# An audio tower on one core: first form products move from GpSimd to VectorE, and three steps change their place in the queues

### What is the reference?

```python
d  = x[t] - x[t-1]                                   # zero at t = 0
e  = d @ W_ve.T + b_ve                               # 32 -> 128 features
h  = 0.5*(ewma(e) + reversed ewma(e)) @ W_lin.T + b_lin
n  = layernorm(h)
q, k = l2norm(n @ Wq), l2norm(n @ Wk);  v = n @ (basis @ vc.T)
s  = (q_h k_h^T) * decay_h**max(j-i-1, 0) for j > i  # 4 heads of 32, looks ahead
h  = h + (s @ v) @ (basis @ oc.T).T * 0.1
h  = h + tril(W2) applied after gelu(tril(W1) applied to layernorm(h) + b1) + b2
```

### What does the change do?

- GpSimd's difference over the early columns now waits for the third `bwd_ok`, the long backward scan, instead of `lo0_ok`.
- The first three forms are no longer taken out by ScalarE and multiplied by GpSimd. VectorE does both in one instruction from PSUM (`quads` on VectorE), between its products of chunk 0 and of chunk 1; the third stands behind the low row of the stack, and the scan of decay powers behind all three. Each form has a bank of its own. ScalarE's table load moves behind the copies of `w1_T` and the stack.
- The centring of W1 goes between the first queries of chunk 0 and those of chunk 1, into a part of a bank that they leave free; its copy comes before that of the stack, and the second form waits for it. The turn of the decay powers goes behind `project_kv(0)`, and ScalarE copies them behind `sums_out(0)`.
- On GpSimd the early low words come first and wait for the decay powers as well; `distance(1)` goes behind the scales, ahead of the late products.
- At the end, `last_sum(3)` stands between the two normed halves.

```diff
@@ -221,7 +221,7 @@
             return k1_ps if i == LAST else a_ps
 
         def form_bank(piece):
-            return (k0_ps[:, 0:2 * C], k0_ps[:, 2 * C:4 * C], k1_ps[:, 0:2 * C],
+            return (k0_ps[:, 0:2 * C], k1_ps[:, 0:2 * C], a_ps[:, 0:2 * C],
                     s0_ps[:, 0:LATE], s1_ps[:, 0:LATE], s0_ps[:, 0:LATE])[piece]
 
         def att_bank(part):
@@ -341,12 +341,11 @@
                                    pattern=[[1, D]], channel_multiplier=-1).then_inc(tril_ok, 1)
             pool.wait_ge(tril_ok, 2)
 
-            pool.wait_ge(lo0_ok, 1)
+            pool.wait_ge(bwd_ok, 3)
             pool.wait_ge(x10_ok, 1)
             pool.tensor_tensor(xd[:, rest], x10[:, 1:LATE + 1], x10[:, rest], ALU.subtract).then_inc(rest_ok, 1)
             pool.wait_ge(rest_ok, 1)
             pool.wait_ge(fwd_ok, 2)
-            pool.wait_ge(bwd_ok, 3)
             pool.tensor_tensor(part_z[:, rest], xd[:, rest], fwd[:, rest], ALU.subtract).then_inc(rest_ok, 1)
             pool.wait_ge(rest_ok, 2)
             pool.tensor_tensor(z[:, rest], part_z[:, rest], bwd[:, rest], ALU.add).then_inc(z_rest, 1)
@@ -356,15 +355,9 @@
 
                 group, a = divmod(piece, 3)
                 t0, t1 = GROUPS[group][0] * C, GROUPS[group][1] * C
-                pool.wait_ge(gz_ok, piece + 1)
-                if group == 0:
-                    pool.wait_ge(z0_ok, 1)
-                    pool.wait_ge(z1_ok, 1)
+                pool.wait_ge(gz_ok, piece - 2)
                 pool.tensor_tensor(quad[:, a, t0:t1], gram_z[piece % 3][:, 0:t1 - t0], z[:, t0:t1], ALU.mult)\
                     .then_inc(late_ok, 1)
-
-            for piece in range(3):
-                quads(piece)
 
             def distance(i):
@@ -399,12 +392,13 @@
                                    b2_row.unsqueeze(1).broadcast_to([C, b1 - b0, D]), ALU.add)\
                     .then_inc(h2b_ok, 1)
 
+            pool.wait_ge(zhi_ok, 1)
+            pool.wait_ge(pow_ok, 1)
+            pool.tensor_tensor(z_lo[:, rest], z[:, rest], z_hi[:, rest].bitcast(F32), ALU.subtract).then_inc(zlo_ok, 1)
+
+
+            pool.wait_ge(scale_ok, 1)
             distance(1)
-            pool.wait_ge(zhi_ok, 1)
-            pool.tensor_tensor(z_lo[:, rest], z[:, rest], z_hi[:, rest].bitcast(F32), ALU.subtract).then_inc(zlo_ok, 1)
-
-
-            pool.wait_ge(scale_ok, 1)
             for piece in range(3, 6):
                 quads(piece)
             add_b2(0)
@@ -547,9 +541,7 @@
 
                 group, a = divmod(piece, 3)
                 n = (GROUPS[group][1] - GROUPS[group][0]) * C
-                act.wait_ge(quad_ps, max(piece + 1, 2))
-                if piece >= 3:
-                    act.wait_ge(late_ok, piece - 2)
+                act.wait_ge(quad_ps, piece + 1)
                 act.activation(gram_z[piece % 3][:, 0:n], form_bank(piece), ACT.Identity,
                                bias=gram_lin[:, a:a + 1]).then_inc(gz_ok, 1)
@@ -563,18 +555,16 @@
                            bias=EPS_LN * ONE * ONE, scale=ONE * ONE / D).then_inc(gramc_ok, 1)
             act.activation(gram_c[0:2 * CH, :], a_ps[0:2 * CH, D:D + 1], ACT.Copy, scale=ONE * ONE)\
                 .then_inc(gramc_ok, 1)
-            act.activation(table_in[:, :], keep[:, 0:1], ACT.Sqrt).then_inc(table_ok, 1)
-            for piece in range(3):
-                gram_out(piece)
+            act.wait_ge(w1_ps, 1)
+            act.activation(w1_T[:, :], k1_ps[:, 3 * D:4 * D], ACT.Copy).then_inc(w1_ok, 1)
             act.wait_ge(stack_ps, 1)
             act.activation(w_stk[:, :], r_ps[0:STK, :], ACT.Copy).then_inc(stkhi_ok, 1)
-            act.wait_ge(keypow_ps, 1)
-            act.wait_ge(w1_ps, 1)
-            act.activation(key_pow[:, :], a_ps[0:C, 0:D], ACT.Copy).then_inc(keypow_ok, 1)
-            act.activation(w1_T[:, :], a_ps[:, D:2 * D], ACT.Copy).then_inc(w1_ok, 1)
+            act.activation(table_in[:, :], keep[:, 0:1], ACT.Sqrt).then_inc(table_ok, 1)
             act.wait_ge(z_rest, 1)
             act.activation(z_hi[:, 0:LATE], z[:, 0:LATE], ACT.Copy).then_inc(zhi_ok, 1)
             sums_out(0)
+            act.wait_ge(keypow_ps, 1)
+            act.activation(key_pow[:, :], a_ps[0:C, 0:D], ACT.Copy).then_inc(keypow_ok, 1)
             roots(0)
             h_out(0)
             gram_out(3)
@@ -831,17 +821,31 @@
                     dve.tensor_scalar(xn[n][:, b, :], h2[n][:, b, :], rstd2[n][:, b:b + 1], None, ALU.mult)\
                         .then_inc(xn5_ok, 1)
 
+            def quads(piece):
+
+                t0, t1 = GROUPS[0][0] * C, GROUPS[0][1] * C
+                dve.wait_ge(quad_ps, piece + 1)
+                dve.wait_ge(gramc_ok, 2)
+                dve.wait_ge(z0_ok, 1)
+                dve.wait_ge(z1_ok, 1)
+                dve.scalar_tensor_tensor(out=quad[:, piece, t0:t1], in0=form_bank(piece),
+                                         scalar=gram_lin[:, piece:piece + 1], in1=z[:, t0:t1],
+                                         op0=ALU.add, op1=ALU.mult).then_inc(quad_ok, 1)
+
             for h in range(H):
                 decay(h)
             dve.wait_ge(bwd_ok, 2)
             backward(0, LATE, keep[:, 1:LATE + 1], bwd[:, LATE:LATE + 1])
             for h in range(H):
                 probs(0, h)
-            dve.tensor_tensor_scan(powers[:, :], dec_col[:, 2:3].broadcast_to([D, C + 1]), first_one[:, :],
-                                   0.0, ALU.mult, ALU.add).then_inc(pow_ok, 1)
+            quads(0)
+            quads(1)
             dve.wait_ge(stkhi_ok, 1)
             dve.tensor_tensor(w_stk[LOW, :], r_ps[LOW, :], w_stk[LOW, :].bitcast(F32), ALU.subtract)\
                 .then_inc(wstk_ok, 1)
+            quads(2)
+            dve.tensor_tensor_scan(powers[:, :], dec_col[:, 2:3].broadcast_to([D, C + 1]), first_one[:, :],
+                                   0.0, ALU.mult, ALU.add).then_inc(pow_ok, 1)
             probs(1, 0)
             probs(1, 1)
             squared(0)
@@ -877,9 +881,9 @@
             for part in range(2):
                 residual(LAST, part)
                 statistics(LAST, part)
+            last_normed(0)
             last_sum(LAST - 2)
-            for part in range(2):
-                last_normed(part)
+            last_normed(1)
             last_sum(LAST - 1)
             for part in range(2):
                 last_sum(LAST, part)
@@ -924,7 +928,6 @@
                 pe.wait_ge(pad_ok, 2)
                 pe.wait_ge((lo0_ok, lo1_ok)[j], 1)
                 if j == 1:
-                    pe.wait_ge(qkT_ok, 1)
                     pe.wait_ge(oT_ok, 1)
                     pe.wait_ge(qkbias_ok, 1)
                 for n, (col, landed) in enumerate(((Q0, q_s), (K0, k_s))):
@@ -967,13 +970,15 @@
                     pe.wait_ge(gramc_ok, 4)
                     pe.wait_ge(z0_ok, 1)
                     pe.wait_ge(z1_ok, 1)
+                if piece == 1:
+                    pe.wait_ge(w1_ok, 1)
                 if piece == 3:
                     pe.wait_ge(z_rest, 1)
                     pe.wait_ge(prob_ok, H + 1)
                 if piece == 4:
                     pe.wait_ge(prob_ok, H + 2)
                 if piece == 5:
-                    pe.wait_ge(gz_ok, 4)
+                    pe.wait_ge(gz_ok, 1)
                 for b in range(B):
                     rows = slice(b * CH, (b + 1) * CH)
                     ins = pe.matmul(form_bank(piece)[rows, :], gram[rows, a, :], z[rows, t0:t1], start=True, stop=True)
@@ -985,10 +990,10 @@
                 if group == 0:
                     pe.wait_ge(ones_ok, 2 * B)
                     pe.wait_ge(wstk_ok, 1)
+                    pe.wait_ge(quad_ok, 3)
+                else:
+                    pe.wait_ge(gz_ok, 2)
                     pe.wait_ge(late_ok, 3)
-                else:
-                    pe.wait_ge(gz_ok, 5)
-                    pe.wait_ge(late_ok, 6)
                 for a in range(3):
                     ins = pe.matmul(sum_bank(group)[SLOT[a] * CH:(SLOT[a] + 1) * CH, 0:t1 - t0],
                                     ones_blk[:, min(a, 1), :], quad[:, a, t0:t1], start=True, stop=True)
@@ -1024,7 +1029,7 @@
                 if i < 2:
                     stacked(i)
                 if i == 0:
-                    pe.wait_ge(gz_ok, 3)
+                    pe.wait_ge(quad_ok, 3)
                 else:
                     pe.wait_ge(st_ok, i)
                 if i == 2:
@@ -1046,7 +1051,6 @@
                 if i == 0:
                     stacked(i)
                     pe.wait_ge(keypow_ok, 1)
-                    pe.wait_ge(w1_ok, 1)
                 elif i < LAST:
                     pe.wait_ge(h2_ok, B * i)
                 else:
@@ -1064,7 +1068,7 @@
                 if i > 0:
                     pe.wait_ge(prob_ok, H * i)
                 if i == 2:
-                    pe.wait_ge(gz_ok, 6)
+                    pe.wait_ge(gz_ok, 3)
                     pe.wait_ge(ss_ok, 2)
                 if i >= 3:
                     pe.wait_ge(gT_ok, i - 2)
```

(18 more changed lines are left out.)

### What did one profiled run look like?

The page is one execution under the profiler, slowest core; times in us unless marked ns, Lnnn a source line. Parts: engine busy times, 40 slices in busy tenths (PEclk is TensorE's granted clock), DMA queues, the critical chain, the costliest instruction groups (busy, mean ns, idle before and its releaser), DMA issues.

```text
span 74.9 us, 2789 instructions
## 1 busy us (share of the span) xinstructions
PE 67.3 (90%) x1089; PEld 52.4 (70%) x1089; DVE 54.8 (73%) x175; ACT 42.1 (56%) x97; POOL 34.4 (46%) x49
## 2 busy tenths in 40 slices
PE   4999988995999999999999999999999979958930
PEld 4998867672645956995698759995799766734820
DVE  4789999919396790599968996599926896981340
ACT  0738486994574228859936548266646336647400
POOL 4204503969739648651282606642192002678600
PEclk9999999999999999999999999999999999999999
DMA  0980033241251436200002100040002200004053
GB/s 4 243 286 13 0 122 86 55 100 55 87 171 43 106 62 129 63 4 0 0 9 77 60 0 9 0 137 13 0 0 71 79 0 0 0 0 137 9 176 97
DMA packets 5319, 4.68 MB, mean 63 GB/s; under 512 B 3102, under 2 KB 4679, under 8 KB 5304
## 3 DMA queue, kind: packets, MB, share of 16 engines
q1 hardware_dynamic: 4966, 4.26, 20.6%
q10 hardware_dynamic: 340, 0.24, 1.1%
HBM read 2.17 MB, written 2.33 MB: 60 GB/s over the span
## 4 chain that ended last, share of the span: by engine, by line
PE 57%; DVE 19%; ACT 7%; issue 5%; DMA 4%; POOL 2%; SPq 1%; DVEq 0%; POOLq 0%
PE kra_ps L1103 8%; PE kra_ps L1129 6%; PE s_ps L1075 6%; DVE prob L742 6%; PE s_ps L1162 6%; PE s_ps L1179 6%; DMA xt<-in_x_dram 4%; PE kra_ps L1090 4%; PE s_ps L979 4%; PE kra_ps L1033 3%; PE kra_ps L1056 2%; POOL quad L363 2%; PE kra_ps L1115 2%; DVE z L663 2%; ACT L566 2%
## 5 line engine op out<-in xcount | busy, mean ns | idle before, releaser
L742 DVE TENSOR_TENSOR prob<-s_ps,dmask 125x500 f32<-125x500 f32 x24 | 14.8, 671 | 0.6 <-PE s_ps L1075 0.4
L398 POOL TENSOR_TENSOR h_b<-h,w_ffn 125x512 f32<-125x512 f32 (+1 forms) x7 | 7.8, 1123 | 6.1 <-DVE h L806 3.9
L376 POOL TENSOR_TENSOR q_dec<-qT,powers 128x500 f32<-128x500 f32 x5 | 5.8, 1164 | 9.6 <-ACT qT L484 9.6
L514 ACT ACTIVATE xn<-h,rstd 125x128 f32<-125x128 f32 x20 | 6.4, 389 | 4.8 <-POOL rstd L388 4.8
L806 DVE SCALAR_TENSOR_TENSOR h<-kra_ps,rec,h_tok 125x128 f32<-125x128 f32 x24 | 6.8, 343 | 1.7 <-PE kra_ps L1129 1.7
L1103 PEld LDWEIGHTS kra_ps<-prob,v_sc 125*32 125x32 f32 x192 | 5.1, 109 | 3.3 <-issue 2.0
L792 DVE TENSOR_TENSOR y<-s_ps,h_b 125x512 f32<-125x512 f32 (+1 forms) x6 | 3.9, 648 | 4.7 <-PE s_ps L1179 4.7
L1103 PE MATMUL kra_ps<-prob,v_sc 125*32 125x125 f32 x192 | 6.8, 272 | 0.6 <-DVE prob L742 0.5
L363 POOL TENSOR_TENSOR quad<-gram_z,z 128x250 f32<-128x250 f32 (+1 forms) x6 | 5.8, 986 | 3.0 <-ACT gram_z L553 3.0
L1075 PE MATMUL s_ps<-qT,kT 32*125 32x125 f32 x192 | 6.9, 279 | 0.0
L388 POOL TENSOR_TENSOR rstd<-ve,minus_half 125x4 f32<-125x4 f32 (+1 forms) x7 | 6.6, 946 | 0.6
(11 more groups left out here) (179 smaller groups left out, 139.9 us busy)
## 6 DMA issues: line engine op xcount, KB each, us to landing
out_dram<-y SPq DMA_DIRECT2D x5, 224.0 KB
z_stk<-high_words SPq DMA_DIRECT2D x12, 62.5 KB, 2.1
z_stk<-low_words SPq DMA_DIRECT2D x6, 62.5 KB, 2.1
high_words<-z_hi SPq DMA_DIRECT2D x1, 250.0 KB, 2.4
low_words<-z_lo SPq DMA_DIRECT2D x1, 250.0 KB, 3.7
out_dram<-y SPq DMA_DIRECT2D x2, 112.0 KB
w_base<-in_w_base_dram SPq DMA_DIRECT2D x1, 192.0 KB, 3.0
w_ffn<-in_w_ffn_dram SPq DMA_DIRECT2D x1, 192.0 KB, 3.1
```

Source lines behind the costliest of these rows:

```text
L398: pool.tensor_tensor(h2_b[n][:, b0:b1, :], h2[n][:, b0:b1, :], b2_row.unsqueeze(1).broadcast_to([C, b1 - b0, D]), ALU.add)\
L514: act.activation(xn[n][:, b, :], h2[n][:, b, :], ACT.Copy, scale=rstd2[n][:, b:b + 1])\
L742: dve.tensor_tensor(prob[i % 2][:, h, :, :], sc_ps[h][0:C, 0:W4].rearrange("p (b t) -> p b t", b=B), dmask[:, h, :].unsqueeze(1).broadcast ...
```

### What were the times without the change?

| | |
|---|---|
| median of 3 runs | 76.55 us (76.45 to 76.85) |
| the profiled execution | 76.60 us |
| its span in the profile | 74.9 us |
| TensorE busy in the span | 67.3 us (90%) |
| VectorE busy | 54.8 us (73%) |
| ScalarE busy | 42.1 us (56%) |
| GpSimd busy | 34.4 us (46%) |
| chain that ended last | TensorE 57%, VectorE 19%, ScalarE 7%, issue 5%, DMA 4%, GpSimd 2% |

### What was expected?

TensorE was taken as full from 22.0 us on, so only its entry there and the tail count: 1.07 + 0.33 = 1.40 off 76.55 gives 75.15, 75.1 us; range 74.5 to 76.1.

### Did it help?

The kernel now needs 1.4% less time.

The changed kernel takes 75.86 us (median of 4 runs, 75.57 to 76.29), against 76.7 for the kernel before in the same comparison (4 runs). The ratio is 0.9859, 95% interval 0.9815 to 0.9902: 1.08 us less on 76.7, interval 0.75 to 1.42. The two medians by themselves differ by 0.84. The forecast was 1.4 us less. The profiled execution took 75.57 us with a span of 73.8 (76.60 and 74.9 before). TensorE is busy 67.0 us (91%), VectorE 55.0 (75%), ScalarE 41.4 (56%), GpSimd 32.4 (44%).

What follows compares the result with a forecast made beforehand.

Steps and rivals of the forecast that it cites:

- Edit 1: GpSimd's difference behind the long backward pass: VectorE's addition falls from 1.07 to 0.37 us, its next work moves up 0.70.
- rival (b): VectorE's long addition was not held by GpSimd: it stays at 1.07 us, the kernel takes 75.5 us; chance 0.10.
- Edit 2: Centring between the first queries on TensorE: second projections start at 9.8, 0.3 us gained, first forms at 13.57.
- Edit 3: First forms from PSUM on VectorE, 0.39 us each: sums at 16.3 against 17.89, of which 1.07 us reach TensorE.
- my upper end for the forms: VectorE's first forms at 0.61 us each instead of 0.39: 1.2 us gained at the sums instead of 1.6.
- Rival (a): VectorE's forms are held by GpSimd's last pass too: sums at 17.4, only the tail gains, 76.2 us; chance 0.10.
- my 1.07: Gain in us reaching TensorE ahead of its full stretches: the residual's projection starts at 18.25 against 19.32.
- rival (c): Late early channels hold ScalarE's rounding: the residual's projection starts 1.2 us later, kernel slower at 77.4 us; chance 0.05.
- Edit 4: Fourth sum between the normed halves at the end: norming starts 0.46 us earlier, 0.33 gained at the large projection.

Runs made afterwards that it cites:

- fewer waits: The changed kernel with VectorE's three forms waiting for the form in PSUM alone, three other waits removed; 76.27 us, ratio 0.9911 to the kernel before.
- no fillers: The changed kernel without the two unread matmuls on TensorE ahead of the centring; 75.73 us, ratio 0.9834 to the kernel before.
- the second job: The changed kernel run again with no edit, beside the kernel before; 75.98 us, ratio 0.9882.
- difference only: The kernel before with only GpSimd's difference moved behind the long backward scan; 76.66 us, ratio 0.9944, and once more 76.45 us, 0.9940.
- load moved: The kernel before with only ScalarE's table load moved behind the copies, ahead of the rounding; 77.45 us, ratio 1.0063.

### Why was the prediction right, and where it was off?

**Edit 1: as forecast.** The addition took 0.29 against 0.37 forecast, the products ended at 14.11 against 14.2, the channels were ready at 15.25 against 15.4. With the difference put back the addition is at 1.07, which refutes rival (b). GPSIMD Engine Reference of the Trainium skill (section 8, Key points) says that GpSimd shares its SBUF interfaces with VectorE, with contention for instructions that have two SBUF inputs; the trace agrees (0.29 and 1.07, and 0.41 and 1.40 for the scan).

**Edit 2: as forecast.** Second projections at 9.77 (9.8), forms on TensorE at 13.55 (13.57). What I didn't see is that the fillers in the same place cost 0.42.

**Edit 3: the mechanism held, the term of VectorE's forms was too small.** I took 0.39 for each, and 16.15 for the end of the third; it was 16.55. The measured pitch: 0.60 from the first to the second (14.24, 14.84), 0.50 to the weights' row (15.34), 0.73 to the third (16.07), and 0.48 for a form by itself. Against my 0.39 twice, 0.65 and 0.40 that is 0.21, 0.11, 0.08 and 0.08 more, less 0.06 for the earlier start. Two causes are shown. The second form waited for its arrival from TensorE and lost 0.18 with its waits (fewer waits, no fillers); without the fillers it followed the first after 0.39 (14.12, 14.51), so my 0.39 was not too small as a pitch. And a form by itself takes 0.48 to its end, which counts for the last one. Why 0.50 passes from a form to the weights' row and 0.73 from there to the third form is not shown; 0.50 to 0.52 and 0.72 to 0.73 stand in the other kernels with these forms too. Of the 0.08 there, 0.04 is my own: the row's 0.69 went into the sum as 0.65. That my upper end for the forms gave sums at 16.7 and they came at 16.69 is luck: three forms of 0.61 instead of 0.39 are 0.66 more, which gives 16.95 and a gain of 0.95, not the 1.2 that stands there. Rival (a) falls: a form takes 0.48 with GpSimd idle (at 16.07) and no more inside its pass (no fillers: two in 0.85), so these are not held, even with a column and `z` both in SBUF.

Behind the sums the working held: the value projection 0.56 behind them (17.25), then transpose, copy (18.13 + 0.29) and the residual's projection at 18.55 against 18.25, so 0.3 of the 0.4 arrive there. Counted from E the front gained 11.09 - 10.46 = 0.63; with E itself 0.14 earlier in this pair of executions it is 0.77 on the clock, against my 1.07. Nothing of it was lost in the full stretches (retrieval at E + 13.46 before and 12.82 after). ScalarE's rounding never waited, so rival (c)'s place was not reached, as forecast. GpSimd's low words did not follow the rounding directly, as I had written: they wait for the powers scan and start at 17.05, where the rounding ended at 16.28; TensorE did not stand for them.

**Edit 4: half of the term.** I had the projection 0.15 behind ScalarE's copy, and so it is (0.14). What failed is the copy's own time and the projection's: the copy came 0.12 later against the statistics, since GpSimd's power started 0.20 instead of 0.08 behind its addition, and the projection took 1.08 instead of 1.01. Net 0.16, measured alone 0.15, against 0.33.

**The sum** of the pair of profiled executions: E 0.14, front 0.63, tail 0.16, and 0.17 behind the last sum make the 1.10 between the spans, 74.9 and 73.8. Of these only 0.79 belong to the change; the 0.14 goes with the clock at the start, and the 0.17 belongs to the end of that execution (behind the last sum it has 2.8 us, its repeat 2.9 as the kernel before). The ratio's 1.08 has an interval down to 0.75, and the second job's 0.9882 is 0.91. The times themselves fall in two groups. The kernel before took 76.33 to 76.97 us in 29 of its 69 runs over all jobs and 77.06 to 77.49 in the other 40, the changed kernel 75.53 to 75.87 in six of ten and 76.13 to 76.53 in four; the profiled executions of these two kernels lie as their clock's start does (76.60 and 75.57 low, 76.53 high). Group against group, by their means, it is 0.86 and 0.89 less. I sorted these groups after the fact, but they agree with the 0.79 of the profiles: the change is worth 0.8 to 0.9 us, and the forecast of 1.4 missed by 0.5 to 0.6, within its range.

### What carries over to other kernels?

Where VectorE and GpSimd both read SBUF, look for a VectorE instruction with two SBUF inputs that ends just behind a GpSimd pass: move one of the two, and then look where the pass now lies, since the hold goes with it (0.31 us here for a single wait, and a new hold of 1.0). What stands longest on the chain need not be what binds: taking 1.28 us of ScalarE off it alone brought 0.10 at its place and made the kernel slower, while the sums came 1.06 earlier from E with the products moved as well, and the copy that came late next gave back 0.44 at its place. And when two executions are compared, look first at how fast the first matmuls ran: here the start alone moves a run by more than most edits.

### What did the runs show of the hardware that was not expected?

- The first centring matmuls, two passes of 256 columns, took 0.68 to 0.70 us in four of these executions, 0.91 and 1.02 in one each, and 1.14 to 1.20 in five; of the changed kernel's own two, 0.68 and 1.20. It goes with the moment at which TensorE's pace doubles and the record of a granted clock of 1.00 (the 2.4 GHz level) begins: at 4.38 to 4.93 us in the first four, at 5.44 and 5.67 in the next two, and at 5.92 to 7.11 in the five, with TensorE at unread matmuls from 1.10 us on in all of them. E lies between 8.09 and 8.99 with it, which is more than a single edit here is worth. Why the rise comes when it does is not shown.
- GpSimd's power instruction of chunk 4 starts 0.20 to 0.23 us behind its addition in every kernel with the new order on GpSimd, and 0.08 in the kernel before and the two that keep its order (difference only, load moved). The cause is open.
- The stop of 0.10 to 0.28 us inside the sums came in four executions of eleven and has no releaser in the trace. Open as well.
